# The last two tiles of a mixed, routed layer interwoven on TensorE

## The diff under test

The last two tiles, 14 and 15, leave the loop. The twelve steps of each are cut otherwise: a side part of 392 adjoining columns (64 ranks, the base's second half, 64 ranks, 8 gate columns) into bank 1 of main_ps, and a base part of 256 (the base's first half) into bank 0. TensorE's order is: mixing of tile 15; side part of 14, with the transpose of 13 ahead of its step 6; LoRA of 13; eight steps of the base part of 14; side part of 15, with the transpose of 14 ahead of its step 9; the last four steps of the base part of 14; LoRA of 14; base part of 15, with the transpose of 15 ahead of its step 6; LoRA of 15, second half first. VectorE adds the bias for tiles 11 and 12 in one turn of its loop, for 13 and 14 in the next and for 15 in the one behind, and finishes tile 14 between the routing and the last split of tile 15. The last tile's second half is stored before its first.

```diff
-    SIDE = H + E
+    SIDE = H + BASE + H + E
...
-    LAST_TURN_AT = 1, 7
+
+
+    TAIL = LAST - 1, LAST
+    STEPS_BETWEEN = 8
+
+    TAIL_TURN_AT = 6, 9, 6
...
+        def side_sums(t):
+
+            return main_ps[t % 2][:, 1, 0:SIDE]
+
+        def base_sums(t):
+
+            return [main_ps[t % 2][:, 0, 0:BASE], main_ps[t % 2][:, 1, H:H + BASE]]
+
+        def two_runs(of, step, count):
+            first = of[:, 0:count]
+            return bass.AP(first.tensor, first.offset, [first.ap[0], [step, 2], [1, count]])
...
-            for half in range(2):
+            for i, half in enumerate((1, 0)):
                 n = slice(half * BASE, (half + 1) * BASE)
-                sp.wait_ge(result_ready, LAST + half + 1)
+                sp.wait_ge(result_ready, LAST + i + 1)
                 sp.dma_start(out_tiles[LAST, :, n], x_sb[:, LAST, n]).then_inc(stored, 16)
...
-            def finish(t):
-                dve.wait_ge(base_done, t + 1)
-                dve.wait_ge(xb_ready, t + 1)
+            def finish(t, sums):
                 tile = x_sb[:, t, :].rearrange("p (h n) -> p h n", h=2)
-                dve.tensor_tensor(tile, main_ps[t % 2][:, :, 0:BASE], tile, ALU.add)\
-                    .then_inc(result_ready, 1)
+                dve.tensor_tensor(tile, sums, tile, ALU.add).then_inc(result_ready, 1)
 
             select(0)
             select(1)
@@ -428,30 +441,49 @@
             select(2)
             dve.wait_ge(experts_ready, 1)
 
-            for t in range(1, TILES):
+            def route_tail(t):
+                side = side_sums(t)
+                route_tile(t, two_runs(side, H + BASE, H), side[:, SIDE - E:SIDE])
+
+            for t in range(1, LAST):
                 before = main_ps[(t - 1) % 2]
                 route_tile(t - 1, before[:, :, BASE:HALF], before[:, 1, HALF:HALF + E])
                 if t == 1:
                     low_b()
                 if t + 2 < TILES:
                     select(t + 2)
-                if t == LAST:
-                    side = y_ps[0][:, 0:2 * SIDE].rearrange("p (h n) -> p h n", h=2)
-                    route_tile(LAST, side[:, :, 0:H], side[:, 1, H:SIDE])
-                low_hwT(t - 1)
-                if t + 1 < TILES:
+                if t < LAST - 1:
+                    low_hwT(t - 1)
                     low_y(t + 1)
-                add_bias(t - 1)
-                if t == LAST:
-                    low_hwT(LAST)
+                else:
+                    low_y(t + 1)
+                    low_hwT(t - 1)
+
+                if t < LAST - 2:
+                    add_bias(t - 1)
+                if t == LAST - 3:
+                    add_bias(LAST - 3)
+                if t == LAST - 2:
+                    add_bias(LAST - 2)
+                    add_bias(LAST - 1)
+                if t == LAST - 1:
                     add_bias(LAST)
-                finish(t - 1)
-
+                dve.wait_ge(base_done, t)
+                dve.wait_ge(xb_ready, t)
+                finish(t - 1, before[:, :, 0:BASE])
+
+            route_tail(LAST - 1)
+            low_hwT(LAST - 1)
+            route_tail(LAST)
+            dve.wait_ge(base_done, LAST)
             dve.wait_ge(xb_ready, TILES)
-            for half in range(2):
+
+            finish(LAST - 1, two_runs(main_ps[(LAST - 1) % 2].ap().rearrange("p h n -> p (h n)"), 512 + H, BASE))
+            low_hwT(LAST)
+            for i, half in enumerate((1, 0)):
                 n = slice(half * BASE, (half + 1) * BASE)
-                dve.wait_ge(base_done, LAST + half + 1)
-                dve.tensor_tensor(x_sb[:, LAST, n], main_ps[LAST % 2][:, half, 0:BASE], x_sb[:, LAST, n],
+                dve.wait_ge(base_done, LAST + i + 1)
+                dve.tensor_tensor(x_sb[:, LAST, n], base_sums(LAST)[half], x_sb[:, LAST, n],
                                   ALU.add).then_inc(result_ready, 1)
 
         @block.tensor
@@ -479,11 +511,6 @@
                 y, w = ((y_hi, w_hi), (y_hi, w_lo), (y_lo, w_hi))[n]
                 return y[t % 2][:, c * P:(c + 1) * P], w[:, c, :]
 
-            def side_columns(w):
-
-                first = w[:, BASE:BASE + SIDE]
-                return bass.AP(first.tensor, first.offset, [first.ap[0], [HALF, 2], [1, SIDE]])
-
             def main_step(t, i, c, n):
                 y, w = operands(c, n, t)
                 for half in range(2):
@@ -500,19 +527,14 @@
                     pe.wait_ge(hwT_lo_ready, t - 1)
                 pe.transpose(hwT_ps[t % 2][:, 0:P], hw[t % 2][:, :], ident[:, :]).then_inc(hwT_done, 1)
 
-            def lora(t, by_half=False):
+            def lora(t, sums):
                 pe.wait_ge(hwT_lo_ready, t + 1)
-                parts = ((hwT_hi, b_hi), (hwT_hi, b_lo), (hwT_lo, b_hi))
-                order = [(n, half) for n in range(3) for half in range(2)]
-                if by_half:
-                    order.sort(key=lambda x: x[1])
-                for n, half in order:
-                    h, w = parts[n]
-                    last = pe.matmul(main_ps[t % 2][:, half, 0:BASE], h[t % 2][:, :],
-                                     w[:, half * BASE:(half + 1) * BASE],
-                                     start=False, stop=n == 2, skip_group_check=True)
-                    if (n, half) == order[-1] or by_half and n == 2:
-                        last.then_inc(base_done, 1)
+                for n, (h, w) in enumerate(((hwT_hi, b_hi), (hwT_hi, b_lo), (hwT_lo, b_hi))):
+                    for half in range(2):
+                        last = pe.matmul(sums[half], h[t % 2][:, :],
+                                         w[:, half * BASE:(half + 1) * BASE],
+                                         start=False, stop=n == 2, skip_group_check=True)
+                last.then_inc(base_done, 1)
 
             warm_up(WARM_BEFORE)
             pe.wait_ge(own_cond_ready, 1)
@@ -543,7 +565,7 @@
                 main_step(0, i, c, n)
 
             pe.wait_ge(ident_ready, 1)
-            for t in range(1, LAST):
+            for t in range(1, LAST - 1):
                 if t > 1:
                     mix_tile(t + 1)
                 if t == 1:
@@ -561,28 +583,53 @@
                     if i == LORA_AT:
                         if t == 1:
                             pe.wait_ge(b_lo_ready, 1)
-                        lora(t - 1)
+                        lora(t - 1, [main_ps[(t - 1) % 2][:, half, 0:BASE] for half in range(2)])
                     main_step(t, i, c, n)
 
-
-            pe.wait_ge(y_lo_ready, TILES)
-            side = y_ps[0][:, 0:2 * SIDE].rearrange("p (h n) -> p h n", h=2)
-            for i, (c, n) in enumerate(ORDER):
-                y, w = operands(c, n, LAST)
-                last = pe.matmul(side, y, side_columns(w), start=i == 0, stop=i == STEPS - 1)
-            last.then_inc(main_done, 1)
-            pe.wait_ge(result_ready, LAST - 1)
-            for i, (c, n) in enumerate(ORDER):
-                y, w = operands(c, n, LAST)
-                for half in range(2):
-                    pe.matmul(main_ps[LAST % 2][:, half, 0:BASE], y, w[:, half * HALF:half * HALF + BASE],
-                              start=i == 0, stop=i == STEPS - 1)
-                if i == LAST_TURN_AT[0]:
-                    turn(LAST - 1)
-                if i == LAST_TURN_AT[1]:
-                    turn(LAST)
-                    lora(LAST - 1)
-            lora(LAST, by_half=True)
+            def side_step(t, i):
+                y, w = operands(*ORDER[i], t)
+                last = pe.matmul(side_sums(t), y, w[:, BASE:ALL], start=i == 0, stop=i == STEPS - 1)
+                if i == STEPS - 1:
+                    last.then_inc(main_done, 1)
+
+            def base_step(t, i):
+                y, w = operands(*ORDER[i], t)
+                pe.matmul(base_sums(t)[0], y, w[:, 0:BASE], start=i == 0, stop=i == STEPS - 1)
+
+
+            one, two = TAIL
+            mix_tile(two)
+            pe.wait_ge(y_lo_ready, one + 1)
+            pe.wait_ge(result_ready, one - 1)
+            for i in range(STEPS):
+                if i == TAIL_TURN_AT[0]:
+                    turn(one - 1)
+                side_step(one, i)
+            lora(one - 1, [main_ps[(one - 1) % 2][:, half, 0:BASE] for half in range(2)])
+            for i in range(STEPS_BETWEEN):
+                base_step(one, i)
+            pe.wait_ge(y_lo_ready, two + 1)
+            pe.wait_ge(result_ready, two - 1)
+            for i in range(STEPS):
+                if i == TAIL_TURN_AT[1]:
+                    turn(one)
+                side_step(two, i)
+            for i in range(STEPS_BETWEEN, STEPS):
+                base_step(one, i)
+            lora(one, base_sums(one))
+            for i in range(STEPS):
+                if i == TAIL_TURN_AT[2]:
+                    turn(two)
+                base_step(two, i)
+            pe.wait_ge(hwT_hi_ready, TILES)
+            for half in (1, 0):
+                n = slice(half * BASE, (half + 1) * BASE)
```

(38 more changed lines are left out.)

## The program it belongs to

```python
y = einsum('bct,bcd->bdt', x, W[condition])
result = einsum('bnd,od->bno', y, W_base) + b_base
probs = softmax(einsum('bnd,ed->bne', y, W_gate))
top_p, top_i = top_k(probs, 2); top_p = top_p / sum(top_p)
route_w = sum(one_hot(top_i) * top_p)
h = einsum('bnd,erd->bner', y, A)              # 8 experts x 16 ranks
delta = einsum('bner,eor->bno', h * route_w, B)
out = x + result + delta
```

## Where the time went without the edit

| | before |
|---|---|
| device time, median of 3 runs | 95.94 us (95.65 to 96.42) |
| the profiled execution's own time | 96.31 us |
| its span | 94.5 us |
| PE (TensorE matmul) busy | 90.9 us, 96% of the span, 652 instructions |
| PEld (weight load, overlaps PE) busy | 88.0 us, 93% |
| DVE (VectorE) busy | 65.5 us, 69% |
| ACT (ScalarE) busy | 23.8 us, 25% |
| POOL (GpSimd) busy | 16.3 us, 17% |
| chain that ended last | PE 96% |
| granted TensorE clock | 9 of 9 in all 40 slices |

### Its profile

The page is one execution under the profiler, slowest core; times in us unless marked ns, Lnnn a source line. Parts: engine busy times, 40 slices in busy tenths (PEclk is TensorE's granted clock), DMA queues, the critical chain, the costliest instruction groups (busy, mean ns, idle before and its releaser), DMA issues.

```text
span 94.5 us, 1834 instructions
## 1 busy us (share of the span) xinstructions
PE 90.9 (96%) x652; PEld 88.0 (93%) x652; DVE 65.5 (69%) x232; ACT 23.8 (25%) x56; POOL 16.3 (17%) x29
## 2 busy tenths in 40 slices
PE   6999999999999999999999999999999999999980
PEld 2598999999999999999999999999999999999970
DVE  2786997867675767767675758768675758568880
ACT  5147722312213040312213040313113040311300
POOL 5168303210303030210303030301200000000000
PEclk9999999999999999999999999999999999999999
DMA  1999173422507060522407070433506020302005
GB/s 41 292 354 351 50 205 112 142 90 77 152 0 229 0 217 19 143 86 98 131 5 219 12 222 7 121 111 108 131 22 200 0 111 0 118 0 111 0 17 205
DMA packets 6360, 10.65 MB, mean 113 GB/s; under 512 B 1008, under 2 KB 1616, under 8 KB 6352
## 3 DMA queue, kind: packets, MB, share of 16 engines
q1 hardware_dynamic: 5760, 10.25, 33.1%
q0 software_dynamic: 448, 0.23, 1.1%
q10 hardware_dynamic: 144, 0.07, 0.2%
HBM read 6.35 MB, written 4.19 MB: 112 GB/s over the span
## 4 chain that ended last, share of the span: by engine, by line
PE 96%; DVE 0%; DVEq 0%; issue 0%
PE main_ps L491 57%; PE y_ps L473 15%; PE main_ps L511 12%; PE hwT_ps L461 3%; PE main_ps L578 3%; PE main_ps L526 2%; PE hwT_ps L501 2%; PE y_ps L572 1%; PE hwT_ps L473 0%; DVE x_sb L454 0%; DVEq L67 0%; DVEq L453 0%; PE main_ps L519 0%
## 5 line engine op out<-in xcount | busy, mean ns | idle before, releaser
L491 PE MATMUL main_ps<-w_hi,y_hi 128*128 128x320 f32 x120 | 29.0, 322 | 0.0
L491 PE MATMUL main_ps<-w_lo,y_hi 128*128 128x320 f32 x120 | 28.8, 321 | 0.0
L491 PE MATMUL main_ps<-w_hi,y_lo 128*128 128x320 f32 x120 | 27.6, 311 | 0.0
L242 POOL DMA_INDIRECT mixw<-cond_w,row_ids x14 | 14.1, 1004 | 48.3 <-PE y_ps L473 46.1
L491 PEld LDWEIGHTS main_ps<-w_hi,y_lo 128*128 128x128 f32 x120 | 20.3, 188 | 0.0
L491 PEld LDWEIGHTS main_ps<-w_lo,y_hi 128*128 128x128 f32 x120 | 19.8, 189 | 0.1
L491 PEld LDWEIGHTS main_ps<-w_hi,y_hi 128*128 128x128 f32 x120 | 19.3, 190 | 0.4 <-ACT w_hi L265 0.2
L473 PE MATMUL y_ps<-mix,x_sb 128*128 128x128 f32 x124 | 16.7, 277 | 0.0
L473 PEld LDWEIGHTS y_ps<-mix,x_sb 128*128 128x128 f32 x124 | 15.9, 194 | 0.1
L275 ACT ACTIVATE second<-top 128x1 f32<-128x1 f32 x16 | 4.7, 296 | 44.0 <-DVE top L374 44.0
L414 DVE TENSOR_TENSOR x_sb<-main_ps,x_sb 128x512 f32<-128x512 f32 x15 | 10.4, 691 | 5.4 <-PE main_ps L511 5.3
(11 more groups left out here) (64 smaller groups left out, 75.1 us busy)
## 6 DMA issues: line engine op xcount, KB each, us to landing
x_sb<-x SPq DMA_DIRECT2D x16, 256.0 KB, 2.8
out<-x_sb SPq DMA_DIRECT2D x15, 256.0 KB
w_raw<-w_all SPq DMA_DIRECT2D x4, 324.0 KB, 3.5
b_raw<-b_lora SPq DMA_DIRECT2D x1, 256.0 KB
bias_sb<-bias SPq DMA_DIRECT2D x1, 256.0 KB, 4.1
out<-x_sb SPq DMA_DIRECT2D x2, 128.0 KB
mixw<-cond_w,row_ids POOLq DMA_INDIRECT x14, 2.5
table<-cond_w ACTq DMA_DIRECT2D x1, 64.0 KB, 2.0
```

The source lines that it names most:

```text
L242: pool.indirect_dma_start(mixw[:, t, :], None, cond_w, bass.IndirectOffsetOnAxis(row_ids[:, t:t + 1], 0))\
L491: last = pe.matmul(main_ps[t % 2][:, half, 0:n_cols], y, w[:, half * HALF:half * HALF + n_cols], start=i == 0, stop=i == STEPS - 1)
```

## A guess before measuring

TensorE was taken to bound the kernel's end, from tile 14 to the last LoRA products. The terms -0.5 + 0.05 - 0.15 gave -0.6 us, so 95.3 us, range 94.7 to 96.1.

## Timing with the edit

Faster: a run takes 0.65% less time than it did.

| | before | changed |
|---|---|---|
| device time, median of 22 runs each | 96.05 us | 95.45 us |
| ratio to before, 95% interval | | 0.9935 (0.9917 to 0.9954) |
| the profiled execution's own time | 96.31 us | 95.55 us |
| its span | 94.5 us | 93.7 us |
| PE busy, instructions | 90.9 us, 652 | 89.8 us, 640 |

The change brings 0.6 us, 0.65%; the interval runs from 0.44 to 0.80 us and leaves out both no change and a gain of 1%. The medians are of all runs; the ratio leaves out slow ones, those over 1.5% above the fastest of their kernel.

The account below looks back on a forecast made before the run.

Parts of the forecast that it names:

- The gain in tile 15: In tile 15, 36 matmuls become 24: 4.12 us falls to 3.61, 0.5 us less, all on the path.
- The line through two widths: Estimate for a 392-column matmul from 0.118 us at 256 columns and 0.150 at 320 to 328: 0.183 us.
- The stall: TensorE's waits under the new order, including the side part's wait for tile 13's final addition: 0.05 us.
- Ranks and additions in time: Routed ranks come 1.42 us behind the main products, against 1.88 us of matmuls; VectorE's 0.7 us additions fit between.
- The very end: Behind VectorE's last work: 2.31 us may lose an estimated 0.15, tile 14's store no longer crowding the last two.
- The strongest way to the slower side: VectorE's order comes late at two waits, each stopping TensorE about half a microsecond: 96.4 us; slower by over 1% 0.09.

## Looking back

### Why the prediction was right, and which of its terms were off

The forecast was 0.6 us less, to 95.3 us; measured were 96.05 us before and 95.45 changed. The mechanism was right: fewer matmuls in the last tile. That the 0.6 came out to the tenth is partly luck, since the terms were off in both directions:

| | forecast | in the traces |
|---|---|---|
| matmuls of tile 15 | -0.5 | -0.57 |
| stall of TensorE | +0.05 | +0.17 |
| last matmul to end of VectorE's last addition | not named | -0.06 |
| from there to the end of the span | -0.15 | -0.04 |
| sum | -0.6 | -0.50 |

Read directly from the traces, from the start of the mixing of tile 15 (the last) to the end, it is 0.52 us; the difference of the device times is known to between 0.44 and 0.80.

**The main cause.** The gain is twelve matmuls fewer in the last tile, on TensorE, which bounds the tail. The last tile's 36 matmuls became 24 with nearly the same columns (648 instead of 656 in each of the twelve steps). A matmul of 144 columns took TensorE 0.111 us, one of 256 0.118, one of 392 0.178. Widening the 144 to 240 columns in the kernel before left its time at 96.01 us (ratio 1.0002). Cutting the 392 back into 256 and 136, all else as in the changed kernel, took it to 96.00 us, which is the time before the change. What was bought is twelve instructions that cost 0.11 us each, whether they held 144 or 240 columns: 1.29 us in all, of which the columns that moved into the 392 took 0.72 back.

The Trainium skill, "TensorE: Matmul & The Clock Gate", section "LDWEIGHTS (loading the stationary operand)", gives the loading of the stationary operand as its columns divided by 1.2 GHz, for the 128 columns here an estimate of 107 ns. The measured floor of 111 to 112 ns lies 4 to 5 ns above it. The trace points the same way: where a weight load of the changed kernel came late, at 85.07, the next one followed at 85.18, 0.11 us behind it. That the weight load, and no other part of a matmul, makes the floor was not tried in a run. The same page of the Trainium skill, section "Back-to-back issue gap", gives an isolated gap of N / 2.4 + 2.5 ns, an estimate of 109 ns for 256 columns and 166 for 392; the traces have 118 and 178, and the traces decide.

**The gain in tile 15** was put at 0.5 us, with an estimated 0.183 us for 392 columns. It measured 1.29 + 24 x 0.118 = 4.12 us before and 12 x (0.178 + 0.118) = 3.55 after: 0.57 us. The line through two widths was slightly too steep.

**The stall** was put at 0.05 us. This term was the most wrong: it was 0.17 us. In the changed kernel the last tile's side part (392 columns) overwrites the sums of tile 13, so it waits for VectorE's final addition of tile 13. The prediction set that addition's end, 0.72 us behind the LoRA products, against the end of the eight base steps, 0.94 behind them, and took the 0.2 us between for room. But matmuls overlap, and a matmul's weight load leads it. In the trace the addition ended at 84.95. The last matmul in front started at 84.89, and the weight load of the next one was due at that same moment: 0.06 us too early instead of 0.2 us to spare. The load started at 85.07, 0.12 us behind the addition's end, and that delay passed whole to the matmuls. With one step more in between, the load came only 0.05 us late, but the stretch from the start of the mixing of tile 15 to the start of the last matmul shrank by 0.08 us (10.47 instead of 10.55) and not by 0.17, because the LoRA products of tile 14 then had to wait for their operand (0.07 us).

**Ranks and additions in time.** The prediction said that the routed ranks would come early enough for each transpose, and that VectorE's additions would fit in between. For the transposes that held: both transposes of the last two tiles take 0.11 us in the chain, with no other engine in it. The room was small in one place. With the last two tiles one behind the other, TensorE stood still ahead of the LoRA products of tile 14, and that same stretch was 10.79 us instead of 10.55 (10.97 before). So the interweaving keeps 0.24 us of what the wide parts bring. It brings none by itself: with it, but with the 392 columns cut into 256 and 136, the kernel took 96.00 us, what it took before.

**The very end** was put at -0.15 us, because the store of tile 14 would no longer crowd the last two stores. This term was too large as well. From the end of VectorE's last addition to the end of the span the traces show 2.29 us before and 2.25 changed, 0.04 less, although the DMA engines were busy there for 57% of the time before and 35% after. With the store held back in the changed kernel it was 2.28 us. The last addition also ended 0.06 us sooner behind the last matmul, which the prediction had not named; giving the bias addition of tile 15 its late place again made this piece 0.14 us longer. So the spread bias additions are a small part of the gain, on the end of VectorE's own work.

**The strongest way to the slower side**, two waits of half a microsecond each from VectorE's order, did not come. One wait of 0.17 us did.

### What to carry to other kernels

Where TensorE bounds, count matmuls as well as columns: below some 256 columns a matmul with its own weight load was nearly as dear as at 256, so a narrow side product that is pulled ahead for latency should take other columns along that have to be computed anyway. Then look at where the latency it hid is to be hidden now, because part of the saving can come back as a wait. When you ask whether TensorE will have to wait, count to the moment when the weight load of the waiting matmul is due, not to the end of the matmul in front: here that lay 0.28 us earlier (84.89 against 85.17 in the chain of waits), and a load started up to 0.12 us behind the end of the VectorE operation that released it.

### What the runs showed of the hardware beyond what was expected

- Starts of fp32r matmuls with their own weight load lay 0.111 us apart at 144 columns, 0.112 at 240, 0.118 at 256, 0.149 at 320 to 328 and 0.176 to 0.178 at 392, at a granted clock of 1.00 (2.4 GHz).
- Amid matmuls of 256 columns each weight load started together with the matmul before its own (84.78 for the matmul of 84.89). A wait held the load, not only the matmul.
- A weight load that waited for VectorE's addition of 512 columns started 0.11 to 0.12 us behind its end in three traces (85.07 behind 84.95, 84.72 behind 84.61, 84.78 behind 84.66). Behind a split of transposed ranks it was 0.05 us (87.38 behind 87.33).
- A transpose cost its 0.11 us mostly behind itself. In the changed kernel one starts at 86.78, the next side matmul already at 86.81, and the one behind that at 87.07, 0.26 us later instead of 0.18.
